# Eleven more rows in each copy, and the leftover pairs as four products in quarters of the array

## The chip, the core and the metric

The kernel runs on one core of one Trainium2 chip. The metric is the device time of one execution in microseconds (us), the median of three runs.

## The reference

Two thousand and forty-eight samples each look up 39 rows of 32 numbers, one from each of 39 tables. A cross network with two layers follows, then a small perceptron. `B` is the number of samples, `F` = 39 the number of fields, `D` = 32 the width.

```python
e = jnp.stack([tbl_0[ids[:, 0]], ..., tbl_38[ids[:, 38]]], axis=1)        # (2048, 39, 32)
conv1   = einsum('bid,bjd,ijk->bkd', e, e, W1.reshape(39, 39, 128))
hidden1, final1 = conv1[:, :64], conv1[:, 64:]
conv2   = einsum('bid,bjd,ijk->bkd', e, hidden1, W2.reshape(39, 64, 128))
z = concatenate([final1, conv2], axis=1).sum(axis=2)                       # (2048, 192)
h = maximum(concatenate([z, dense_ctx], axis=1) @ W_top1 + b_top1, 0.0)
h = maximum(h @ W_top2 + b_top2, 0.0)
y = h @ W_top3
```

The change concerns `hidden1`. Its products e[i] * e[j] are symmetric, so 39 * 40 / 2 = 780 pairs of fields are enough, each with the sum of its two weights.

## The kernel before

The samples go in 16 tiles of 128, each tile in two chunks of 64 samples (32 chunks). Until about 150 us the kernel looks up the sixteen small tables on TensorE (one-hot matmuls, L515) and the others by gathers of POOL (L390). The looked-up rows of a tile lie in `emb`, with samples in the partitions. SyncE spills them to the DRAM tensor `xt`, with fields as rows (`spill`, L294 to L320: six transfers `xt<-emb`, and `xt<-xt`, which repeats the first 19 fields behind the last). Then it loads them back, several times over, with fields in the partitions (`load_copy`, L331 to L342).

A **copy** holds the fields of one chunk in a rotated order. One row is 64 samples x 32 = 2048 numbers, 8 KB. Copies 0 to 3 hold three rotations of the 39 fields each, in 117 partitions, where rotation g lies in every third partition from g (`[g::THIRDS]`); copy 4 holds two rotations in 78 partitions, the others cleared once (L799). Each rotation is one transfer of 39 rows, so a chunk takes 14 transfers. `ROTATION` (L74) is chosen so that the seven products of `PRODUCTS` (L33), (0,4), (0,1), (0,2), (1,2), (0,3), (1,3), (2,3), meet each pair of fields once. Product (0,4) has the 39 squares and the 39 pairs at the one distance left over; the six others have 117 pairs each.

The work of a chunk is seven steps, one for each product:

- VectorE (`multiply`, L739 to L758) multiplies two copies slice by slice. A copy has four slices of 512 columns, and a step makes four products of 117x512 in two *banks*. Each bank fills one place of the ring `blocks`, which has four places. In the last two chunks one instruction makes both products of a bank (L752).
- TensorE (`hidden_step`, L417 to L427) multiplies each product by the pair weights `w_pairs` and adds into `hidden`: 117 rows by 64 columns, the two products of a bank in the left and right half of the array's columns. A matmul in f32 shows as two passes in the trace.
- ScalarE sorts `hidden` at the last step (L585, L591), VectorE transposes it (L779), and TensorE contracts it with the fields (`gram_group`, L449), then with `W2` and the second half of `W1` (`final_sums`, L466 and L471), and runs the perceptron (L481 to L498). These stand between the steps of the following chunks, in an order written out by hand in the `pair_body` of each engine.

The order around the change: VectorE runs three steps ahead of TensorE in its program (`AHEAD`), held by the semaphore `hid_pairs` of the ring; TensorE waits on `multiplied` for each bank. Copies 0 to 3 have two buffers each, copy 4 has one. SyncE issues the loads of a chunk in the order 0, 4, 1, 2, 3, each as soon as the last product with that buffer's old content is made (`multiplied`), and puts the three parts of the next tile's spill before copies 4, 2 and 3 of every second chunk. A tile's loads wait for its whole spill (L325). All of these are on SyncE's one queue.

Of the kernel before, what the change touches and what calls it, by code (L numbers as in the profile page):

```python
# [28 lines left out]
SLICE = HALF * D  # L29
COLS = Q * SLICE  # L30
THIRDS = 3
ROWS = THIRDS * F
PRODUCTS = [(0, 4), (0, 1), (0, 2), (1, 2), (0, 3), (1, 3), (2, 3)]  # L33
STEPS = len(PRODUCTS)
LAST = STEPS - 1
# [38 lines left out]
ROTATION = [(0, 0, 0), (1, 2, 5), (4, 10, 12), (15, 19, 18)]  # L74
LEFT, = set(range(1, F // 2 + 1)) - {min((ROTATION[v][g] - ROTATION[u][g]) % F, (ROTATION[u][g] - ROTATION[v][g]) % F)
                                     for u, v in PRODUCTS if v < 4 for g in range(THIRDS)}
ROTATION.append((0, LEFT))
COPIES = len(ROTATION)

AGAIN = max(r for rs in ROTATION for r in rs)  # L80
XROWS = F + AGAIN


BANKS = 2
PAIR = [(0, 2), (1, 3)]
RING = 4
AHEAD = 3

NEMB = 2
COPY_USES = [[t for t, uv in enumerate(PRODUCTS) if u in uv] for u in range(COPIES)]  # L90
LOAD_ORDER = sorted(range(COPIES), key=lambda u: COPY_USES[u][0])

# [3 lines left out]
def since(count, first):  # L96
    return count >= first
# [6 lines left out]
def build(nc, dense, ids, hot_ids, hot_rows, stack_c, tables, pairs, finals, layers, xt, hot_t, hot_kept_rows, y_out):  # L104
    with ExitStack() as ctx:
        def sb(name, shape, dt):
            return ctx.enter_context(nc.sbuf_tensor(name, shape, dt))
# [6 lines left out]
        turned = sb("turned", [P, 2, PLACES, GS], F32)  # L114
        gst = [turned[:, u] for u in range(2)]
        copies = sb("copies", [P, 2 * COPIES - 1, COLS], F32)
        x_copy = [[copies[0:ROWS, 4 * s + u if u < 4 else 8, :] for s in range(2 if u < 4 else 1)] for u in range(COPIES)]
        blocks = sb("blocks", [P, 2 * RING, SLICE], F32)
        xdiag = sb("xdiag", [P, HALF, GM], F32)
        arena = sb("arena", [P, (FH + F1) * 2 * P], F32)  # L120
# [9 lines left out]
        w_pairs = sb("w_pairs", [P, STEPS, HID + HALF_HID], F32)  # L130
# [8 lines left out]
        rows = sb("rows", [P, 2, TILES, 2, D], F32)  # L139
# [1 line left out]
        stack = sb("stack", [P, D], BF16)  # L141


        w_mirrored = xdiag[:, :, :].rearrange("p a b -> p (a b)")[0:ROWS, 0:STEPS * (HID + HALF_HID)].rearrange("p (t k) -> p t k", t=STEPS)
        hot_table = [weights[0:HOT_P, n % TABLES * PART_WORDS:n % TABLES * PART_WORDS + 3 * HOT_C[n] * D].rearrange("p (c s d) -> p s c d", c=HOT_C[n], s=3)
                     for n in range(N_HOT)]
        upper = [weights[0:HOT_P, n % TABLES * PART_WORDS:n % TABLES * PART_WORDS + 3 * HOT_C[n] * D].bitcast(BF16).rearrange(
# [12 lines left out]
        hidden = ctx.enter_context(nc.psum_tensor("hidden", [P, 2, BANKS, 512], F32))  # L160
# [26 lines left out]
        w1_loaded = sem("w1_loaded")  # L187
# [31 lines left out]

        SPILLS = 2 * len(PARTS) - 1  # L220
        N_GROUPS = len(GROUPS)
        PAIRS_A_CHUNK = STEPS * BANKS
        PAIRS_A_TILE = 2 * PAIRS_A_CHUNK
        GATHERS = F - N_HOT
        FIRST_SPILLED = [10, 12, 13]
        FIRST_LOADED = 14
        AT_ONCE = 12

        def pairs_done(chunk, t, bank):

            return PAIRS_A_CHUNK * chunk + BANKS * t + bank + 1

        def gram_places(k, chunk, j):

# [18 lines left out]

        def loads_done(u, tile, k):

            return 16 * len(ROTATION[u]) * (tile + 1 if len(x_copy[u]) == 2 else 2 * tile + k + 1)

        @block.sync
        def _(sp):
            sp.dma_start(ids_tile[0][:, :], ids_t[0]).then_inc(ids_loaded[0], 16)  # L260
            sp.dma_start(hot_in, hot_ids.rearrange("n b -> (n b)").rearrange("(p t) -> p t", p=P)).then_inc(hot_in_loaded, 16)
            sp.dma_start(w_pairs[0:ROWS, :, :], pairs[0]).then_inc(w1_loaded, 16)
            sp.dma_start(w_mirrored, pairs[1]).then_inc(w1_loaded, 16)
            sp.wait_ge(hot_cast, 1)
            sp.dma_start(hot_t.rearrange("n b -> (n b)").rearrange("(p t) -> p t", p=P), hot_narrow).then_inc(hot_stored, 16)
# [65 lines left out]
            def load_copy(p, u, k, v):  # L331
                chunk = 4 * p + 2 * u + k
                ahead = len(x_copy[v])
                if since(chunk, ahead):
                    sp.wait_ge(multiplied, pairs_done(chunk - ahead, COPY_USES[v][-1], BANKS - 1))
                elif v == 4:
                    sp.wait_ge(cleared, 3)
                elif chunk == 1:
                    sp.wait_ge(hot_looked, COPIES_FREE)
                for g, r in enumerate(ROTATION[v]):  # L340
                    sp.dma_start(x_copy[v][k % ahead][g::THIRDS, :],  # L341
                                 xt[u, r:r + F, k, :]).then_inc(copied[v][k % ahead], 16)  # L342

            def first_tile():
                for n in range(N_HOT):
# [24 lines left out]
            for tile in range(TILES):  # L370
                p, u = tile // 2, tile % 2
# [43 lines left out]
        def _(pe):  # L415

            def hidden_step(k, chunk, t):  # L417
                if t == 0 and since(chunk, 2):
                    pe.wait_ge(hid_turned, 2 * chunk - 2)
                for bank in range(BANKS):  # L420
                    pe.wait_ge(multiplied, pairs_done(chunk, t, bank))
                    for c in range(2):
                        at = 2 * ((PAIRS_A_CHUNK * k + BANKS * t + bank) % RING) + c
                        mm = nc.tensor.matmul(hidden[64 * c:64 * c + 64, k % 2, bank, :],  # L424
                                              w_pairs[0:ROWS, t, bank * HALF_HID:bank * HALF_HID + HID],
                                              blocks[0:ROWS, at, :], start=(t == 0), stop=(t == LAST))
                    mm.then_inc(hid_pairs, 1)  # L427

            def gram_group(k, chunk, j):
# [147 lines left out]
        def _(act):  # L577
# [130 lines left out]
                    if j // 2 + 5 < N_HOT:  # L708
                        load_table(j // 2 + 5)
            copy_rows(LOOKUPS - 1)  # L710
            act.wait_ge(cleared, 3)
            pair_body(0, True)
            act.wait_ge(mlp_loaded, 16)
            for p in range(1, PAIRS):
# [9 lines left out]
        def _(dve):  # L724
# [11 lines left out]
            def two_slices(tile, bank):  # L736
                return tile[:, :].rearrange("p (c b n) -> p c b n", c=2, b=BANKS)[:, :, bank, :]

            def multiply(p, k, t):  # L739
                chunk = 4 * p + k  # L740
                u, v = PRODUCTS[t]
                for w in (u, v):
                    if COPY_USES[w][0] == t:
                        dve.wait_ge(copied[w][k % len(x_copy[w])], loads_done(w, 2 * p + k // 2, k % 2))
                for bank in range(BANKS):
                    n = PAIRS_A_CHUNK * k + BANKS * t + bank
                    if since(chunk, 1) or n >= RING:
                        dve.wait_ge(hid_pairs, pairs_done(chunk, t, bank) - RING)
                    at = 2 * (n % RING)
                    a, b = x_copy[u][k % len(x_copy[u])], x_copy[v][k % len(x_copy[v])]  # L750
                    if chunk >= CHUNKS - 2:
                        op = nc.vector.tensor_tensor(blocks[0:ROWS, at:at + 2, :], two_slices(a, bank),  # L752
                                                     two_slices(b, bank), ALU.mult)
                    else:
                        for c, q in enumerate(PAIR[bank]):
                            cols = slice(q * SLICE, (q + 1) * SLICE)
                            op = nc.vector.tensor_tensor(blocks[0:ROWS, at + c, :], a[:, cols], b[:, cols], ALU.mult)  # L757
                    op.then_inc(multiplied, 1)  # L758

            def copy_gram2(chunk, j):  # L760
# [35 lines left out]
            nc.vector.memset(arena[:, (FH - 1) * 2 * P:], 0.0).then_inc(cleared, 1)  # L796
            dve.wait_ge(hot_in_loaded, 16)
            nc.vector.tensor_copy(hot_narrow, hot_in).then_inc(hot_cast, 1)
            nc.vector.memset(x_copy[4][0], 0.0).then_inc(cleared, 1)  # L799
            dve.wait_ge(w1_loaded, 32)  # L800
            nc.vector.tensor_tensor(w_pairs[0:ROWS, :, :], w_pairs[0:ROWS, :, :], w_mirrored, ALU.add).then_inc(w_ready, 1)
            dve.wait_ge(w_ready, 1)
            nc.vector.memset(xdiag[:, :, :], 0.0).then_inc(cleared, 1)
            def split(n):
# [18 lines left out]
            dve.wait_ge(cleared, 3)  # L823
            dve.wait_ge(hot_consts_loaded, 32)
            split(0)
            split(1)
# [52 lines left out]
def layouts(W1, W2, W_top1, b_top1, W_top2, b_top2, W_top3, dense):  # L879
# [13 lines left out]
    pairs = np.zeros((2, ROWS, STEPS, HID + HALF_HID), "float32")  # L893
    for t, (u, v) in enumerate(PRODUCTS):
        for g in range(min(len(ROTATION[u]), len(ROTATION[v]))):
            for i in range(F):
                a, b = (i + ROTATION[u][g]) % F, (i + ROTATION[v][g]) % F
                for side, row in enumerate([w1[a, b], w1[b, a]][0:1 if a == b else 2]):
                    pairs[side, THIRDS * i + g, t, 0:HID] = row[0:HID]
                    pairs[side, THIRDS * i + g, t, HID:] = row[0:HALF_HID]  # L900

    fin2 = np.zeros((FH, P, CONV2), "float32")
    fin2.reshape(FH * P, CONV2)[0:F * HID] = W2
# [3 lines left out]
    for c in range(4):  # L907
        n, n_top = len(range(c, F, 4)), len(range(c, TOP, 4))
# [12 lines left out]
    rows = np.zeros((4, SLOT, TILES // 4, P), "float32")  # L921
# [28 lines left out]
```

## Time and profile before

| what | value |
|---|---|
| median of 3 runs | 871.07 us (870.41 to 874.74) |
| profiled execution | 874.35 us |
| its span, first to last instruction | 872.2 us |
| busy share of PE, DVE, ACT, POOL | 94%, 88%, 69%, 51% |
| mean granted clock of TensorE | 0.988 of 2.4 GHz |

The span is what the views divide. The profiled execution has 2.15 us around its span, and lies 3.3 us above the median. PE is TensorE, PEld its weight loads, DVE VectorE, ACT ScalarE, POOL GpSimd and SP SyncE; an SPq line is a transfer's issue on SyncE's queue. DMA shares count sixteen engines as one. A kilobyte in the views of DMA issues is 1024 bytes.

### The profile page before, as it was taken

How to read it: one execution, taken by the hardware profiler on the slowest of the kernel's cores; microseconds unless marked ns; L12 is line 12 of the kernel's file. 1: busy time of each engine (PE TensorE's matmuls, PEld its weight loads, DVE VectorE, ACT ScalarE, POOL GpSimd, SP SyncE). 2: the span in 40 equal slices, each digit the busy share in tenths (PEclk: the TensorE clock that was granted, in tenths of full speed). 3: DMA queues.
4: the chain of work that ended last, by engine and by line, in shares of the span. 5: the costliest groups of instructions: out<-in, count | busy, mean ns of one | idle time of the engine just before them, and what ended most of it. 6: DMA issues, size and time to landing. Idle time of an engine off the chain costs nothing.

```text
span 872.2 us, 17074 instructions
## 1 busy us (share of the span) xinstructions
PE 824.2 (94%) x6232; PEld 490.2 (56%) x6232; DVE 771.6 (88%) x1340; ACT 602.2 (69%) x1587; POOL 443.1 (51%) x388
## 2 busy tenths in 40 slices
PE   1999899887999999999999999999999999999997
PEld 0566555222646564746474656565656565656576
DVE  5999899996889999999899999999999999999841
ACT  1334323386787878787878787878787878787871
POOL 5788840754464656565656564656565656200000
PEclk9999999998999999999999999999999999999988
DMA  4366776798898988888988888888888888888200
GB/s 132 134 145 147 191 237 203 182 265 241 256 242 248 254 250 239 246 243 241 243 251 244 264 242 247 240 235 247 252 242 240 252 245 246 237 257 269 81 1 1
DMA packets 143112, 188.29 MB, mean 216 GB/s; under 512 B 112363, under 2 KB 120763, under 8 KB 125045
## 3 DMA queue, kind: packets, MB, share of 16 engines
q1 hardware_dynamic: 128228, 178.40, 70.1%
q0 software_dynamic: 12288, 6.32, 5.1%
q10 hardware_dynamic: 2512, 2.49, 0.9%
q8 instruction: 49, 0.80, 0.4%
q14 instruction: 35, 0.28, 0.1%
HBM read 172.92 MB, written 19.21 MB: 220 GB/s over the span
## 4 chain that ended last, share of the span: by engine, by line
PE 52%; DVE 31%; DMA 9%; issue 3%; SPq 3%; ACT 1%; DVEq 0%; ACTq 0%
PE hidden L424 24%; DVE blocks L757 18%; PE sums L449 8%; PE sums L466 7%; DMA copies<-xt 7%; PE hidden L515 4%; DVE arena L820 3%; DVE copies L820 3%; DVE turned L820 3%; PE sums L491 3%; SPq L341 3%; PE sums L471 2%; DVE turned L779 2%; PE sums L481 2%; PE sums L483 1%
## 5 line engine op out<-in xcount | busy, mean ns | idle before, releaser
L390 POOL DMA_INDIRECT emb<-in_tbl,ids_tile x384 | 442.9, 1153 | 311.6 <-PE hidden L424 209.1
L757 DVE TENSOR_TENSOR blocks<-copies 117x512 f32<-117x512 f32 x840 | 519.7, 687 | 50.3 <-PE hidden L424 23.5
L424 PE MATMUL hidden<-blocks,w_pairs 117*64 117x512 f32 x1792 | 426.5, 603 | 14.7 <-DVE blocks L757 11.4
L614 ACT ACTIVATE arena<-sums 64x480 f32<-64x480 f32 (+2 forms) x936 | 293.7, 314 | 132.6 <-PE sums L449 100.3
L424 PEld LDWEIGHTS hidden<-blocks,w_pairs 117*64 117x64 f32 x1792 | 149.9, 136 | 215.6 <-DVE blocks L757 90.9
L449 PEld LDWEIGHTS sums<-xdiag,turned 64*103 64x103 f32 x2000 | 99.8, 169 | 77.9 <-issue 28.7
L602 ACT ACTIVATE xdiag<-turned 32x468 f32<-32x468 f32 (+1 forms) x256 | 118.8, 464 | 4.0 <-DVE turned L733 0.9
L449 PE MATMUL sums<-xdiag,turned 64*103 64x78 f32 x2000 | 113.8, 259 | 0.9
L585 ACT ACTIVATE hid_high<-hidden 32x512 f32<-32x512 f32 x128 | 75.3, 589 | 11.7 <-PE hidden L424 9.8
L466 PE MATMUL sums<-arena,weights 128*128 128x128 f32 x640 | 79.7, 280 | 0.0
L466 PEld LDWEIGHTS sums<-arena,weights 128*128 128x128 f32 x640 | 73.8, 192 | 2.4
L515 PE MATMUL hidden<-arena,weights 125*96 125x512 bf16 (+1 forms) x208 | 47.0, 382 | 18.4 <-DVE arena L820 18.2
L684 ACT ACTIVATE act<-hidden 96x896 bf16<-96x896 f32 x16 | 14.6, 913 | 52.1 <-PE hidden L515 52.1
L515 PE MATMUL hidden<-turned,weights 125*96 125x384 bf16 (+1 forms) x212 | 45.6, 371 | 4.0 <-DVE turned L820 4.0
L820 DVE TENSOR_SCALAR arena<-blocks,row_number 125x1024 bf16<-125x1024 int16 (+1 forms) x104 | 41.1, 468 | 7.6 <-DMA blocks<-hot_t 6.0
L820 DVE TENSOR_SCALAR turned<-blocks,row_number 125x896 bf16<-125x896 int16 (+1 forms) x106 | 41.3, 460 | 4.7 <-PE hidden L515 4.7
L515 PEld LDWEIGHTS hidden<-arena,weights 125*96 125x96 bf16 x208 | 25.5, 127 | 34.9 <-issue 19.1
L684 ACT ACTIVATE hid_high<-hidden 96x1024 bf16<-96x1024 f32 x16 | 16.3, 1020 | 41.5 <-PE hidden L515 41.5
L733 DVE STREAM_TRANSPOSE turned<-emb 128x1248 f32<-128x1248 f32 x16 | 39.4, 2462 | 0.0
L591 ACT ACTIVATE hidden<-hidden 32x512 f32<-32x512 f32 x64 | 36.2, 566 | 1.4
L515 PEld LDWEIGHTS hidden<-turned,weights 125*96 125x96 bf16 x212 | 25.9, 127 | 19.1 <-issue 5.1
L752 DVE TENSOR_TENSOR blocks<-copies 117x1024 f32<-117x1024 f32 x28 | 32.4, 1217 | 4.5 <-PE hidden L424 4.5
(49 smaller groups left out, 470.9 us busy)
## 6 DMA issues: line engine op xcount, KB each, us to landing
copies<-xt SPq DMA_DIRECT2D x448, 312.0 KB
blocks<-hot_t SPq DMA_DIRECT2D x16, 500.0 KB
emb<-in_tbl,ids_tile POOLq DMA_INDIRECT x384
xt<-emb SPq DMA_DIRECT2D x32, 152.0 KB
xt<-xt SPq DMA_DIRECT2D x16, 304.0 KB
hot_kept_rows<-rows SPq DMA_DIRECT2D x8, 480.0 KB, 9.7
emb<-hot_kept_rows SPq DMA_DIRECT2D x15, 256.0 KB, 6.2
xt<-emb SPq DMA_DIRECT2D x32, 104.0 KB
```

The costliest lines, as they stand in the source:

```text
L390: pool.indirect_dma_start(out=emb[u][:, f * D:(f + 1) * D], out_offset=None, in_=tables[f], in_offset=bass.IndirectOffsetOnAxis(ap=ids_til ...
L424: mm = nc.tensor.matmul(hidden[64 * c:64 * c + 64, k % 2, bank, :], w_pairs[0:ROWS, t, bank * HALF_HID:bank * HALF_HID + HID], blocks[0:RO ...
L449: mm = nc.tensor.matmul(into[0:GS, half, r * GM:(r + 1) * GM], gst[k // 2][rows, 2 * place + k % 2, :], xdiag[rows, place, :], start=True, ...
L466: mm = nc.tensor.matmul(fin_conv2, w_fin2[:, n, :], gram2[:, n, cols], start=(n == 0), stop=(n == FH - 1))
L515: mm = nc.tensor.matmul(hidden[0:3 * D, j % 2, bank, skip:512], upper[n][:, c, :], hot_ones[j][:, c, bank * 512 + skip:(bank + 1) * 512], ...
L585: op = nc.scalar.activation(hid_high[32 * q:32 * q + 32, :], hidden[32 * other:32 * other + 32, k % 2, bank, :], ACT.Copy)
L591: op = nc.scalar.activation(hidden[rows, k % 2, 0, :], hidden[rows, k % 2, 1, :], ACT.Copy)
L602: op = nc.scalar.activation(xdiag[rows, places, q % 2 * F:(q % 2 + 1) * F], gst[k // 2][rows, 2 * places.start + k % 2:2 * places.stop:2, ...
L614: op = nc.scalar.activation(out[:, :, cols].rearrange("p h (u b) -> p h u b", u=2), g[rows, i], ACT.Copy)
L733: nc.vector.transpose(gst[u][:, :, HID:GS].rearrange("p r f -> p f r"), emb[u][:, :].rearrange("p (f d) -> p f d", d=D)).then_inc(xt_ready, 1)
L757: op = nc.vector.tensor_tensor(blocks[0:ROWS, at + c, :], a[:, cols], b[:, cols], ALU.mult)
L820: nc.vector.tensor_scalar(hot_ones[j][:, c, skip:], hot_index[n][:, h * HALF_B + skip:(h + 1) * HALF_B], row_number[0:HOT_P, at + c:at + c ...
```

## The change

Copies 0 to 3 now fill 128 partitions. The three rotations lie one behind another in 39 partitions each, and 11 further rows follow: fields 14 to 24 in copies 0 and 1, fields 3 to 13 in copies 2 and 3. Where both copies of a product have the same eleven, it makes eleven squares: products (0,1) and (2,3) take 22 squares so. The other 17 squares and the 39 pairs at the left-over distance are 56 pairs, in 64 partitions: copy 4 is loaded into partitions 64 to 127 alone, in runs of 17, 36 and 11 rows, and meets the upper half of copy 0.

Step 0 then makes two products of 64 rows and 1024 columns: the two slices of bank 0 go to partitions 0 to 63 of one ring place, those of bank 1 to partitions 64 to 127 of the same place. TensorE multiplies the four 64x512 products in the four quarters of the array (two halves of rows, two of columns), after one wait for both. A chunk has 13 ring places in place of 14. The clear of copy 4 goes, and its first load waits for nothing. The weights are laid out anew.

```diff
-ROWS = THIRDS * F
+HALF_ROWS = P // 2
...
-ROTATION.append((0, LEFT))
-COPIES = len(ROTATION)
...
+EXTRA = P - THIRDS * F
+TAIL = THIRDS * F
+EXTRAS = [14, 14, 3, 3]
+
+RUNS = [[(g * F, r, F) for g, r in enumerate(rs)] + [(TAIL, EXTRAS[u], EXTRA)] for u, rs in enumerate(ROTATION)]
+RUNS.append([(HALF_ROWS, 25, 17), (2 * F + 3, 3 + LEFT, F - 3), (TAIL, F - 2, EXTRA)])
+COPIES = len(RUNS)
...
-        PAIRS_A_CHUNK = STEPS * BANKS
+        PAIRS_A_CHUNK = 1 + LAST * BANKS
...
-                elif v == 4:
-                    sp.wait_ge(cleared, 3)
-                elif chunk == 1:
+                elif chunk == 1 and v < 4:
                     sp.wait_ge(hot_looked, COPIES_FREE)
-                for g, r in enumerate(ROTATION[v]):
-                    sp.dma_start(x_copy[v][k % ahead][g::THIRDS, :],
-                                 xt[u, r:r + F, k, :]).then_inc(copied[v][k % ahead], 16)
+                for at, r, n in RUNS[v]:
+                    sp.dma_start(x_copy[v][k % ahead][at:at + n, :], xt[u, r:r + n, k, :]).then_inc(copied[v][k % ahead], 16)
...
+                if t == 0:
+                    pe.wait_ge(multiplied, pairs_done(chunk, 0, 0))
+                    for bank in range(BANKS):
+                        rows = slice(HALF_ROWS * bank, HALF_ROWS * (bank + 1))
+                        for c in range(2):
+                            at = 2 * (PAIRS_A_CHUNK * k % RING) + c
+                            mm = nc.tensor.matmul(hidden[64 * c:64 * c + 64, k % 2, bank, :],
+                                                  w_pairs[rows, 0, bank * HALF_HID:bank * HALF_HID + HID],
+                                                  blocks[rows, at, :], start=True, stop=False)
+                    mm.then_inc(hid_pairs, 1)
+                    return
...
-                                              w_pairs[0:ROWS, t, bank * HALF_HID:bank * HALF_HID + HID],
-                                              blocks[0:ROWS, at, :], start=(t == 0), stop=(t == LAST))
+                                              w_pairs[:, t, bank * HALF_HID:bank * HALF_HID + HID],
+                                              blocks[:, at, :], start=False, stop=(t == LAST))
...
+                a, b = x_copy[u][k % len(x_copy[u])], x_copy[v][k % len(x_copy[v])]
+                if t == 0:
+                    n = PAIRS_A_CHUNK * k
+                    if since(chunk, 1):
+                        dve.wait_ge(hid_pairs, pairs_done(chunk, 0, 0) - RING)
+                    at = 2 * (n % RING)
+                    for bank in range(BANKS):
+                        op = nc.vector.tensor_tensor(blocks[HALF_ROWS * bank:HALF_ROWS * (bank + 1), at:at + 2, :],
+                                                     two_slices(a[HALF_ROWS:, :], bank), two_slices(b[HALF_ROWS:, :], bank), ALU.mult)
+                    op.then_inc(multiplied, 1)
+                    return
...
-            nc.vector.memset(x_copy[4][0], 0.0).then_inc(cleared, 1)
...
-            nc.vector.tensor_tensor(w_pairs[0:ROWS, :, :], w_pairs[0:ROWS, :, :], w_mirrored, ALU.add).then_inc(w_ready, 1)
+            nc.vector.tensor_tensor(w_pairs[:, :, :], w_pairs[:, :, :], w_mirrored, ALU.add).then_inc(w_ready, 1)
```

## Rows read from the trace of the kernel before

**Rows 1.** The page, parts 1 and 2: busy times, and DMA in forty slices.

```profile
PE 824.2 (94%) x6232; PEld 490.2 (56%) x6232; DVE 771.6 (88%) x1340; ACT 602.2 (69%) x1587; POOL 443.1 (51%) x388
...
DMA  4366776798898988888988888888888888888200
```

**Rows 2.** The page, part 4: the chain that ended last, by engine and line.

```profile
PE 52%; DVE 31%; DMA 9%; issue 3%; SPq 3%; ACT 1%; DVEq 0%; ACTq 0%
```

**Rows 3.** The chain in order of time, 440 to 540 us: start, us, what.

```profile
440.00 0.34 PE sums L498 x4
440.34 3.58 PE hidden L424 x16
...
458.34 4.92 DVE blocks L757 x8
...
483.04 0.34 PE sums L498 x4
...
526.08 0.34 PE sums L498 x4
```

**Rows 4.** The waits, 222 to 800 us: total, times, longest.

```profile
DVE blocks L757 <- DMA copies<-xt: 16.4, 16, 2.5
```

**Rows 5.** The tile `copies`, whole run: durations in ns (min/median/max), first and last start.

```profile
L341 SPq DMA_DIRECT2D copies<-xt x448: 720/729/10277, 101.0 to 804.0; - x150
...
L799 DVE MEMSET copies<- x1: 1765/1765/1765, 5.0 to 5.0; 117x2048 f32 x1
```

**Rows 6.** The timeline of SP and DVE, 428 to 470 us: start, us, what.

```profile
429.37 12.24 SPq L341 DMA_DIRECT2D copies<-xt  x13
...
439.19 1.90 DVE L757 TENSOR_TENSOR blocks<-copies 117x512 f32<-117x512 f32 x3 [0.61 <-DMA copies<-xt]
...
447.98 9.20 SPq L313 DMA_DIRECT2D xt<-emb  x2
...
465.82 2.47 SPq L341 DMA_DIRECT2D copies<-xt  x3
```

**Rows 7.** The DMA queues, 440 to 447 us: packets, MB, share of 16 engines.

```profile
q1 hardware_dynamic: 272, 1.68, 79.6%
```

**Rows 8.** Windows, 222 to 800 us: busy times, then clock, DMA share, GB/s.

```profile
222.00:800.00 578.00, 573.69 (x4547) 345.51 (x4548) 533.99 (x860) 466.90 (x1262) 308.67 (x282) 1.00 0.87 247
```

**Rows 9.** The DMA queues, 110 to 112 us, then 103.2 to 104 us.

```profile
q1 hardware_dynamic: 60, 0.25, 31.1%
...
q1 hardware_dynamic: 42, 0.23, 82.1%
```

**Rows 10.** The page, part 6: DMA issues with their number and size.

```profile
copies<-xt SPq DMA_DIRECT2D x448, 312.0 KB
blocks<-hot_t SPq DMA_DIRECT2D x16, 500.0 KB
```

**Rows 11.** The waits, 150 to 222 us.

```profile
DVE blocks L757 <- DMA copies<-xt: 4.3, 3, 2.7
```

**Rows 12.** The timeline of DVE from 790 us, and of SP from 797 us.

```profile
791.25 2.46 DVE L733 STREAM_TRANSPOSE turned<-emb 128x1248 f32<-128x1248 f32 x1
793.93 4.63 DVE L752 TENSOR_TENSOR blocks<-copies 117x1024 f32<-117x1024 f32 x4 [0.22 <-PE hidden L424]
...
821.97 0.70 DVE L779 STREAM_TRANSPOSE turned<-hid_high 128x512 f32<-128x512 f32 x1
...
823.20 4.59 DVE L752 TENSOR_TENSOR blocks<-copies 117x1024 f32<-117x1024 f32 x4
...
797.87 6.91 SPq L341 DMA_DIRECT2D copies<-xt  x9
```

**Rows 13.** The timeline of PE, 486.6 to 487.2 us, at a change of the array's split.

```profile
486.37 0.60 PE L424 MATMUL hidden<-blocks,w_pairs 117*64 117x512 f32 x2
486.89 0.50 PE L449 MATMUL sums<-xdiag,turned 64*103 64x78 f32 x6
```

More of the change, by code:

```diff
@@ L76 @@
                                      for u, v in PRODUCTS if v < 4 for g in range(THIRDS)}
-ROTATION.append((0, LEFT))
-COPIES = len(ROTATION)
-AGAIN = max(r for rs in ROTATION for r in rs)
+EXTRA = P - THIRDS * F
[4 more added lines that the diff above has]
+COPIES = len(RUNS)
+AGAIN = max(r + n for runs in RUNS for _, r, n in runs) - F
 XROWS = F + AGAIN
@@ L116, in build @@
         copies = sb("copies", [P, 2 * COPIES - 1, COLS], F32)
-        x_copy = [[copies[0:ROWS, 4 * s + u if u < 4 else 8, :] for s in range(2 if u < 4 else 1)] for u in range(COPIES)]
+        x_copy = [[copies[:, 4 * s + u if u < 4 else 8, :] for s in range(2 if u < 4 else 1)] for u in range(COPIES)]
         blocks = sb("blocks", [P, 2 * RING, SLICE], F32)
@@ L141, in build @@
         stack = sb("stack", [P, D], BF16)
-        w_mirrored = xdiag[:, :, :].rearrange("p a b -> p (a b)")[0:ROWS, 0:STEPS * (HID + HALF_HID)].rearrange("p (t k) -> p t k", t=STEPS)
+        w_mirrored = xdiag[:, :, :].rearrange("p a b -> p (a b)")[:, 0:STEPS * (HID + HALF_HID)].rearrange("p (t k) -> p t k", t=STEPS)
         hot_table = [weights[0:HOT_P, n % TABLES * PART_WORDS:n % TABLES * PART_WORDS + 3 * HOT_C[n] * D].rearrange("p (c s d) -> p s c d", c=HOT_C[n], s=3)
@@ L227, in build, with pair_of @@
         AT_ONCE = 12
+        def pair_of(t, bank):
+            return 1 + BANKS * (t - 1) + bank if t else 0
         def pairs_done(chunk, t, bank):
-            return PAIRS_A_CHUNK * chunk + BANKS * t + bank + 1
+            return PAIRS_A_CHUNK * chunk + pair_of(t, bank) + 1
         def gram_places(k, chunk, j):
@@ L254, in loads_done @@
         def loads_done(u, tile, k):
-            return 16 * len(ROTATION[u]) * (tile + 1 if len(x_copy[u]) == 2 else 2 * tile + k + 1)
+            return 16 * len(RUNS[u]) * (tile + 1 if len(x_copy[u]) == 2 else 2 * tile + k + 1)
         @block.sync
@@ L261, in _ @@
             sp.dma_start(hot_in, hot_ids.rearrange("n b -> (n b)").rearrange("(p t) -> p t", p=P)).then_inc(hot_in_loaded, 16)
-            sp.dma_start(w_pairs[0:ROWS, :, :], pairs[0]).then_inc(w1_loaded, 16)
+            sp.dma_start(w_pairs[:, :, :], pairs[0]).then_inc(w1_loaded, 16)
             sp.dma_start(w_mirrored, pairs[1]).then_inc(w1_loaded, 16)
@@ L422, in hidden_step @@
                     for c in range(2):
-                        at = 2 * ((PAIRS_A_CHUNK * k + BANKS * t + bank) % RING) + c
+                        at = 2 * ((PAIRS_A_CHUNK * k + pair_of(t, bank)) % RING) + c
                         mm = nc.tensor.matmul(hidden[64 * c:64 * c + 64, k % 2, bank, :],
-                                              w_pairs[0:ROWS, t, bank * HALF_HID:bank * HALF_HID + HID],
-                                              blocks[0:ROWS, at, :], start=(t == 0), stop=(t == LAST))
+                                              w_pairs[:, t, bank * HALF_HID:bank * HALF_HID + HID],
+                                              blocks[:, at, :], start=False, stop=(t == LAST))
                     mm.then_inc(hid_pairs, 1)
@@ L710, in _ @@
             copy_rows(LOOKUPS - 1)
-            act.wait_ge(cleared, 3)
+            act.wait_ge(cleared, 2)
             pair_body(0, True)
@@ L744, in multiply @@
                         dve.wait_ge(copied[w][k % len(x_copy[w])], loads_done(w, 2 * p + k // 2, k % 2))
+                a, b = x_copy[u][k % len(x_copy[u])], x_copy[v][k % len(x_copy[v])]
[9 more added lines that the diff above has]
+                    return
                 for bank in range(BANKS):
-                    n = PAIRS_A_CHUNK * k + BANKS * t + bank
+                    n = PAIRS_A_CHUNK * k + pair_of(t, bank)
                     if since(chunk, 1) or n >= RING:
@@ L749, in multiply @@
                     at = 2 * (n % RING)
-                    a, b = x_copy[u][k % len(x_copy[u])], x_copy[v][k % len(x_copy[v])]
                     if chunk >= CHUNKS - 2:
-                        op = nc.vector.tensor_tensor(blocks[0:ROWS, at:at + 2, :], two_slices(a, bank),
-                                                     two_slices(b, bank), ALU.mult)
+                        op = nc.vector.tensor_tensor(blocks[:, at:at + 2, :], two_slices(a, bank), two_slices(b, bank), ALU.mult)
                     else:
@@ L756, in multiply @@
                             cols = slice(q * SLICE, (q + 1) * SLICE)
-                            op = nc.vector.tensor_tensor(blocks[0:ROWS, at + c, :], a[:, cols], b[:, cols], ALU.mult)
+                            op = nc.vector.tensor_tensor(blocks[:, at + c, :], a[:, cols], b[:, cols], ALU.mult)
                     op.then_inc(multiplied, 1)
@@ L821, in indices_to_ones @@
                                             row_number[0:HOT_P, at + c:at + c + 1], None, ALU.is_equal).then_inc(ones_ready, 1)
-            dve.wait_ge(cleared, 3)
+            dve.wait_ge(cleared, 2)
             dve.wait_ge(hot_consts_loaded, 32)
@@ L892, in layouts, with place @@
     W2 = W2.reshape(F, HID, CONV2)[ORDER].reshape(F * HID, CONV2)
-    pairs = np.zeros((2, ROWS, STEPS, HID + HALF_HID), "float32")
+    pairs = np.zeros((2, P, STEPS, HID + HALF_HID), "float32")
+    def place(row, t, a, b):
+        for side, weight in enumerate([w1[a, b], w1[b, a]][0:1 if a == b else 2]):
+            pairs[side, row, t, 0:HID] = weight[0:HID]
+            pairs[side, row, t, HID:] = weight[0:HALF_HID]
     for t, (u, v) in enumerate(PRODUCTS):
-        for g in range(min(len(ROTATION[u]), len(ROTATION[v]))):
+        for g in range(THIRDS if t else 0):
             for i in range(F):
[L897 to L900, printed above, removed]
+                place(g * F + i, t, (i + ROTATION[u][g]) % F, (i + ROTATION[v][g]) % F)
+        if t and EXTRAS[u] == EXTRAS[v]:
+            for m in range(EXTRA):
+                place(TAIL + m, t, EXTRAS[u] + m, EXTRAS[v] + m)
+    for i in range(F):
+        if i >= HALF_ROWS - F:
+            place(F + i, 0, i, i)
+        place(2 * F + i, 0, i, i if i < 3 else (i + LEFT) % F)
+    for i in range(3):
+        place(TAIL + i + 2, 0, i + LEFT, i)
+    pairs[:, 0:HALF_ROWS, 0] = pairs[:, HALF_ROWS:, 0]
     fin2 = np.zeros((FH, P, CONV2), "float32")
```

## The prediction

> **What bounds the kernel now.** I read the page first. TensorE is busy for 94% of the span and VectorE for 88%, and the DMA line stands at 8 and 9 from the ninth of forty slices to the last three [rows 1]: three resources are nearly full at once, and no share decides between them. The chain that ended last is PE 52%, DVE 31%, DMA 9% [rows 2]. In order of time it repeats every 43.04 us (the four matmuls of L498 at 440.00, 483.04 and 526.08), which is one tile of two chunks, 21.52 us a chunk; in it the pieces of L424 and L449 follow each other nearly without a gap, with a stretch of eight VectorE multiplies (4.92 us) in the place of some [rows 3]. So TensorE sets the pace, VectorE comes close behind.
>
> The waits say how far DMA is from that. Over 222 to 800 us VectorE waited 16.4 us for the copies, in 16 places, the longest 2.5 us [rows 4]. The copies come just in time. Are they early because the queue has room, or is it full? SyncE's issues tell: an issue of L341 takes 0.73 us as a median but up to 10.3 us [rows 5], and the two spills at 447.98 took 9.20 us to issue [rows 6]. An issue that blocks its engine that long finds the queue full. The view of the DMA queues from 440 to 447 us, where only copies are in flight beside a few gathers, gives the reason: queue q1 keeps 79.6% of 16 engines busy, which is 13 engines (13/16 = 81%) [rows 7]. Over 222 to 800 us the mean is 0.87 with gathers and spills [rows 8]. Thirteen engines are full, three are nearly idle.
>
> **How many engines a transfer gets** is what this forecast rests on. A copy's transfer has 39 rows of 8 KB and keeps 13 engines busy; the indices' broadcast has 125 rows of 4 KB, and from 110 to 112 us, when no copy is in flight, q1 is at 31.1% of 16, which is 5 engines [rows 7, 9]. 13 divides 39 and 5 divides 125. In 103.2 to 104.0 us both kinds are in flight, and together they make 82.1%, 13 engines again [rows 9]: the five are among the thirteen, so transfers of few engines fall on the same, first engines. 17 rows have no divisor but 1 and 17, so I expect such a transfer on one engine, and on one that every other copy uses too. 36 rows should get 12, 11 rows 11.
> The Trainium skill says so outright (DMA: Bandwidth & Descriptors, Why a DMA increments its semaphore by 16 and not by 1): the largest number up to 16 that divides the slowest dimension of both sides, the lowest-numbered engines on the hardware queues, and 127 partitions on a single engine. By that rule, the trace agrees for 39 rows (79.6%) and 125 rows (31.1%); no run here shows a count without a divisor yet.
>
> **The change part by part.**
> Loads. Before, a chunk has 14 transfers (448 in all [rows 10]) of three rows an engine: 42 rows on each of 13 engines. After, copies 0 to 3 have three runs of 39 and one of 11 each, so 4 x (9 + 1) = 40 rows on the first engine; copy 4 adds 17 (the whole run), 3 (36 over 12) and 1: 61 rows on the first engine, 44 on the ten behind it, and 576 rows in place of 546 in all.
> Price of a row. In company: q1 moved 1.68 MB in 7.00 us [rows 7], 205 rows, so 13 x 7.00/205 = 0.444 us. Nearly alone: 0.25 MB in 2.0 us on five engines [rows 9] is 25 GB/s an engine, 0.33 us a row. These are the two ends. The rest of a chunk (spills, gathers, gaps) is 21.52 - 42 x 0.444 = 2.9 us.
> The first engine works at 61 rows while the others have 44, so they are idle for 17/61 = 28% of the time. The mixed rate is 0.72/0.444 + 0.28/0.33 = 2.47 rows a us, 0.405 us a row: 61 x 0.405 + 2.9 = 27.6 us a chunk, 6.1 more than now. I take this value, since the first engine meets both kinds of time; the ends are 61 x 0.33 + 2.9 = 23.0 and 61 x 0.444 + 2.9 = 30.0.
> Who feels it: chunks 3 to 31, 29 chunks; the first VectorE waits for copies come after 150 us (three, 4.3 us) [rows 11], and the loads of chunks 0 and 1 lie under the lookups. At the end there is room: the last copy is issued by 804.8 and read at about 825.5 (third multiply of the row at 823.20) [rows 12], 21 us, where in a bound chunk it takes 9.8 (issue 429.37, read 439.19 after a wait for it) [rows 6]; 11 to 12 us of the delay vanish there. So 29 x 6.1 - 12 = +165 us.
> SyncE issues 19 transfers a chunk in place of 14. At 0.82 us each (three in 2.47) [rows 6] that is 15.6 us plus some 3 of spills: below 27.6, hidden behind the first engine. It waits for a full queue longer; behind its wait stand the spills of the next tile, which only wait in the same queue.
> TensorE, step 0. 16 passes (two steps) take 3.58 us [rows 3], so a step takes 1.79. Its four products go to four quarters: if all four overlap, 0.9; if only two at a time, as now, 1.79. The trace has pairs in column halves (L424) and in row halves (L449), no four. I take 0.9 for the gain, 0.9 x 32 = 29 us of TensorE time, and it is worth nothing while the copies come at 27.6 us. The array's split changes before and after step 0 as well; the last pair before a change starts at 486.37, a pair takes 0.43, and L449 begins at 486.89, so a change costs 0.09 us [rows 13], two more a chunk 6 us in all, off the path too.
> The Trainium skill says of this (TensorEngine Tiling (Array Packing), Key Properties) that changing the tiling mode drains the array; charged at a matmul's whole 0.59 us it would eat the gain (2 x 0.59 against 0.9), which the 0.09 of the trace does not bear out.
> VectorE. Step 0 was four multiplies of 512 (eight in 4.92 us, 0.615 each, 2.46 us) [rows 3]; it becomes two of 1024 elements in 64 rows, 1.16 each by the last chunks (four in 4.63) [rows 12]: 2.3 us. Gain 0.1 us a chunk, nothing on the path. Both are now waited for by one step of TensorE: its start waits for the second product, 0.6 us later than now; the ring holds four other products meanwhile.
> Start: a clear of copy 4 goes (1.77 us at 5.0 us [rows 5]), the weights have 128 rows. Both lie 95 us ahead of the first copy: nothing.
>
> **The sum**, against the profiled execution: 872.2 of span plus 2.15 around it is 874.35; plus 165 is 1039. The median of the runs is 871.07, 3.3 lower, so 1036 us. By the ends of the price: 23.0 a chunk gives 1.5 x 29 - 12 = +32, 903 us; 30.0 gives 8.5 x 29 - 12 = +235, 1106 us.
>
> **The rivals.**
> A, the 17 rows are spread. Then the first engines have 45 to 46 rows: 22.9 to 23.3 us a chunk, 1.4 to 1.8 more, 897 to 909, say 903 us. Against it: 39 rows never use 14 or more engines, 125 rows only five.
> B, faster. The 17 rows are spread and contiguous runs land quicker than every third row: below (20.8 - 2.9)/45.5 = 0.39 us a row the copies fall off the path. Then TensorE's chunk of 21.52 less 0.9 plus 0.2 gives 20.8 (VectorE is at 40.5 us of 43.04 a tile: 56 x 0.615, one transpose of 2.46, four of 0.7 and some 0.9 of small work [rows 3, 12], so not yet the bound), 0.7 x 32 = 22 us, 850 us. For it: the alone price is 0.33. Against: the divisor.
> C, no change to within 4 us (0.5%, about what a measurement of this kernel tells): the same spread with a price near 0.41, so that five rows in a hundred more and TensorE's gain cancel, 871 us.
> D, slower still. Contiguous runs collide where they land: if the two outer runs of 39 go at twice the alone price, the first engine has 24 x 0.66 + 20 x 0.444 + 17 x 0.33 + 2.9 = 33.2 us a chunk, +11.7 x 29 - 12 = +327, 1198 us. No row shows a contiguous run of 39.
> The Trainium skill gives the ground for D (SBUF — State Buffer, Door 1: The DMA port swizzle): partitions 0 to 63 share eight of the sixteen ports, 64 to 127 the others. No run here shows it yet.
>
> **How the numbers follow.** The forecast 0.74, A 0.08, B 0.06, C 0.05, D 0.07. The range takes in the forecast with its two ends and A, from 895 to 1100; B, C and D stay out, 18%. Slower by over 0.5% is the forecast, A and D, 0.89; same 0.05; faster 0.06.
>
> **What would show it.** In the changed kernel's steady chunks the DMA share should fall below 0.87 although the kernel waits for copies, with stretches where q1 keeps about 1/16 of the engines busy; VectorE's waits for the copies should grow from 16.4 to over 100 us, TensorE's clock may fall in the gaps, and the period should be near 55 us a tile. Step 0's eight passes should take about 0.9 us. A share of 0.85 or more with a period near 43 would refute the one-engine reading; a period above 60 with all thirteen engines busy would be D.

## The result, and the profile after

The changed kernel takes 1221.7 us (median of ten runs, 1211.4 to 1227.8) against 871.9 us before: 1.399 times as long, 95% interval 1.393 to 1.404. The forecast was 1036 us, within 895 to 1100. The direction and the place of the loss came as forecast, the size did not: the measured delay is 350 us, more than twice the 165 of the sum. The profiled execution took 1231.8 us, 0.8% above that median; all views of the changed kernel are of this one.

The page of the changed kernel, parts 1 and 2, answers to [rows 1].

```profile
PE 906.0 (74%) x6232; PEld 476.9 (39%) x6232; DVE 768.7 (63%) x1279; ACT 601.8 (49%) x1587; POOL 411.4 (33%) x388
...
PEclk9999967777878898878879887877888888878898
DMA  4557768686877778686868686877868685868700
```

VectorE's busy time hardly changed (768.7 us against 771.6), but its share fell from 88% to 63%. None of the four compute engines is full. The DMA line is lower than before and goes up and down. TensorE's mean granted clock was 0.988 before and is 0.85 in this execution. One chunk shows it: TensorE is idle from 348.8 us, is granted 1.00 until 351 and 0.50, the 1.2 GHz level, from 352 to 365 us; step 0, from 357.4 us on, and the next steps run at that level, and from 366 us it is granted 1.00 again. The chain that ended last, part 4 of the page, has changed hands [rows 2]:

```profile
DMA 48%; DVE 24%; SPq 15%; PE 6%; issue 5%; ACT 1%; ACTq 0%; DVEq 0%
DMA copies<-xt 45%; DVE blocks L783 15%; SPq L348 13%; PE hidden L532 3%; DMA xt<-emb 3%; SPq L322 3%; DVE copies L845 2%; DVE turned L845 2%; DVE arena L845 2%; DVE turned L805 2%; DMA blocks<-hot_t 1%; PE sums L483 1%; PE sums L508 0%; DMA hot_t<-turned 0%; PE sums L466 0%
```

The copies are 45% of it, and their issues another 13%. TensorE is 6% of it, so its lower clock accounts for little of the loss. The waits of VectorE from 300 to 1100 us (total, times, longest), where [rows 4] had 16.4 us over 578 us:

```profile
DVE blocks L769 <- DMA copies<-xt: 166.4, 24, 10.4
DVE blocks L783 <- DMA copies<-xt: 140.7, 60, 4.6
```

L769 is step 0, L783 the other steps. Step 0 waits for copies 0 and 4 in each of 24 chunks, 6.9 us on the mean. The same stretch as a window (clock, DMA share and GB/s are the last three):

```profile
300.00:1100.00 800.00, 594.14 (x4156) 302.12 (x4153) 489.49 (x750) 424.53 (x1151) 271.50 (x274) 0.84 0.75 168
```

The DMA share is 0.75 where it was 0.87, and the rate 168 GB/s where it was 247 [rows 8]: fewer engines work, although everything waits for them. Now the DMA queues over two stretches of one chunk, 346 to 350 us and 365.2 to 366.6 us:

```profile
q1 hardware_dynamic: 127, 0.79, 81.9%
...
q1 hardware_dynamic: 7, 0.04, 7.1%
```

In the first, thirteen engines are at work (13/16 = 81%). In the second about one is (1/16 = 6%): five rows of 8 KB in 0.071 x 16 x 1.4 = 1.59 us of packet time, 0.32 us a row, the price of a row nearly alone. The other engines have run dry because nothing new is issued. SyncE stands in the issue of two spills:

```profile
340.13 26.40 SPq L322 DMA_DIRECT2D xt<-emb  x2
```

The timeline of VectorE over the same chunk shows who waits for that:

```profile
354.85 2.46 DVE L769 TENSOR_TENSOR blocks<-copies 64x1024 f32<-64x1024 f32 x2 [10.13 <-DMA copies<-xt]
359.73 2.50 DVE L783 TENSOR_TENSOR blocks<-copies 128x512 f32<-128x512 f32 x4 [2.42 <-DMA copies<-xt]
363.33 2.53 DVE L783 TENSOR_TENSOR blocks<-copies 128x512 f32<-128x512 f32 x4 [1.11 <-DMA copies<-xt]
```

Step 0 waited 10.13 us, and the copies of the next two steps came late as well. The first-engine picture of the forecast is there to be seen. It shows most plainly early in the run, where copy 4's second load, 64 rows issued from 172.79 us, is the only copy on the queue. All DMA from 178.2 to 180.05 us:

```profile
DMA packets 84, 0.06 MB, mean 32 GB/s; under 512 B 78, under 2 KB 78, under 8 KB 78
```

Beside 78 small packets of the spill these are six rows in 1.85 us, 0.31 us each, one behind the other: the end of the 17 rows, on one engine.

What the forecast did not have is in the first of the two stretches above: thirteen engines moved 0.79 MB in 4.00 us, 96 rows, so a row took 13 x 4.00/96 = 0.54 us. Before, it was 0.444 [rows 7].

The transposes of `emb`, one for each of 16 tiles, give the pace of a run (min/median/max in ns, then first and last start in us). Here the changed kernel's:

```profile
L750 DVE STREAM_TRANSPOSE turned<-emb x16: 2458/2467/2478, 146.1 to 1132.0; 128x1248 f32<-128x1248 f32 x16
```

(1132.0 - 146.1)/15 = 65.7 us a tile. The same line of the kernel before runs from 147.1 to 791.2, 42.9 us a tile. This mean over 15 tiles, the slower start included, serves for all runs below.

### The profile page after: what moved, and what is told of

It reads as the page before. It is cut to its first block, busy times and chain, and to the rows that moved or that the text cites. A ratio compares the mean times of both kernels' runs of the same rounds, so it can differ in the third digit from the quotient of the medians.

```text
span 1229.7 us, 17172 instructions
## 1 busy us (share of the span) xinstructions
PE 906.0 (74%) x6232; PEld 476.9 (39%) x6232; DVE 768.7 (63%) x1279; ACT 601.8 (49%) x1587; POOL 411.4 (33%) x388
## 4 chain that ended last, share of the span: by engine, by line
DMA 48%; DVE 24%; SPq 15%; PE 6%; issue 5%; ACT 1%; ACTq 0%; DVEq 0%
DMA copies<-xt 45%; DVE blocks L783 15%; SPq L348 13%; PE hidden L532 3%; DMA xt<-emb 3%; SPq L322 3%; DVE copies L845 2%; DVE turned L845 2%; DVE arena L845 2%; DVE turned L805 2%; DMA blocks<-hot_t 1%; PE sums L483 1%; PE sums L508 0%; DMA hot_t<-turned 0%; PE sums L466 0%
## 5 line engine op out<-in xcount | busy, mean ns | idle before, releaser
L396 POOL DMA_INDIRECT emb<-in_tbl,ids_tile x384 | 411.2, 1071 | 662.2 <-PE hidden L441 468.7
L783 DVE TENSOR_TENSOR blocks<-copies 128x512 f32<-128x512 f32 x720 | 446.2, 687 | 165.8 <-DMA copies<-xt 161.0
L441 PE MATMUL hidden<-blocks,w_pairs 128*64 128x512 f32 x1536 | 444.6, 705 | 106.9 <-DVE blocks L783 98.1
L441 PEld LDWEIGHTS hidden<-blocks,w_pairs 128*64 128x64 f32 x1536 | 118.2, 152 | 386.7 <-DVE blocks L783 289.1
L769 DVE TENSOR_TENSOR blocks<-copies 64x1024 f32<-64x1024 f32 x64 | 78.2, 1222 | 239.5 <-DMA copies<-xt 196.2
L432 PE MATMUL hidden<-blocks,w_pairs 64*64 64x512 f32 x256 | 50.9, 873 | 183.6 <-DVE blocks L769 183.6
L466 PEld LDWEIGHTS sums<-xdiag,turned 64*103 64x103 f32 x2000 | 104.0, 176 | 87.6 <-issue 45.6
L466 PE MATMUL sums<-xdiag,turned 64*103 64x78 f32 x2000 | 118.1, 265 | 1.5
L432 PEld LDWEIGHTS hidden<-blocks,w_pairs 64*64 64x64 f32 x256 | 9.2, 168 | 190.0 <-issue 165.4
```

The costliest lines, as they stand in the source:

```text
L396: pool.indirect_dma_start(out=emb[u][:, f * D:(f + 1) * D], out_offset=None, in_=tables[f], in_offset=bass.IndirectOffsetOnAxis(ap=ids_til ...
L466: mm = nc.tensor.matmul(into[0:GS, half, r * GM:(r + 1) * GM], gst[k // 2][rows, 2 * place + k % 2, :], xdiag[rows, place, :], start=True, ...
L769: op = nc.vector.tensor_tensor(blocks[HALF_ROWS * bank:HALF_ROWS * (bank + 1), at:at + 2, :], two_slices(a[HALF_ROWS:, :], bank), two_slic ...
L783: op = nc.vector.tensor_tensor(blocks[:, at + c, :], a[:, cols], b[:, cols], ALU.mult)
```

## The experiments

Two theories could make the loads dear. **One engine**: the run of 17 rows sits on the first engine, which then has 61 rows a chunk. **Landing place**: the runs of 39 in neighbouring partitions cost more a row than those in every third partition. A rival to the second: the lagging engine throws the others out of step, and that makes rows dear wherever they land. All ratios are against the kernel before on the same chip.

### 17 rows as 16 and 1

```diff
-RUNS.append([(HALF_ROWS, 25, 17), (2 * F + 3, 3 + LEFT, F - 3), (TAIL, F - 2, EXTRA)])
+RUNS.append([(HALF_ROWS, 25, 16), (HALF_ROWS + 16, 41, 1), (2 * F + 3, 3 + LEFT, F - 3), (TAIL, F - 2, EXTRA)])
```

> The run of 17 rows of copy 4 goes as 16 rows and 1 row; all else as changed. If the 17 rows sat on one engine and rows are also dearer for where they land (0.53 to 0.55 us each), the first engine has 46 rows instead of 61: 46 x 0.54 + 3.9 = 28.7 us a chunk against some 33.2 now, about 1090 us. If rows are dear only because one engine lags and the others fall out of step with it, the row goes back to 0.42 us and the time to about 930 us. If one engine for the 17 rows was never the case, 1222 us as now.

Measured 1088.6 us, 1.248 (1.240 to 1.256). The split gains 133 us, so one engine is real, and most of the loss stays, as the 1090 us of the landing place expected: the rival, which gave 930, falls.

```profile
L750 DVE STREAM_TRANSPOSE turned<-emb x16: 2458/2468/2479, 147.6 to 1001.7; 128x1248 f32<-128x1248 f32 x16
```

56.9 us a tile.

### Runs of 39 in every third partition

```diff
+                    rows = slice(at // F, TAIL, THIRDS) if v < 4 and n == F else slice(at, at + n)
-                    sp.dma_start(x_copy[v][k % ahead][at:at + n, :], xt[u, r:r + n, k, :])...
+                    sp.dma_start(x_copy[v][k % ahead][rows, :], xt[u, r:r + n, k, :])...
...
-                place(g * F + i, t, ...)
+                place(THIRDS * i + g, t, ...)
```

> Changed kernel with the runs of 39 rows of copies 0 to 3 landing in every third partition, as before the change; the weights of steps 1 to 6 follow, and step 0 multiplies pairs that are not the reference's. The 17 rows stay one run. If the landing place makes rows dear, they are at 0.42 us again and the first engine's 61 rows give 27.6 to 29.5 us a chunk: 1036 to 1115 us. If the lagging engine makes them dear, no change from 1222 us.

Measured 1125.5 us, 1.290 (1.285 to 1.295): 96 us better than the change, 10 us above the upper end expected. The pace:

```profile
L751 DVE STREAM_TRANSPOSE turned<-emb x16: 2453/2463/2476, 147.3 to 1032.0; 128x1248 f32<-128x1248 f32 x16
```

(1032.0 - 147.3)/15 = 59.0 us a tile.

### Both

> Both edits together: 17 rows as 16 and 1, and runs of 39 in every third partition (step 0 multiplies pairs that are not the reference's). One engine and landing place together explain everything: 46 x 0.42 + 3.9 = 23.2 us a chunk, 905 to 930 us. If something else of the change costs (five more transfers a chunk, the wait of step 0), clearly more than 930 us.

Measured 968.1 us, 1.111 (1.104 to 1.117). The two repairs give 254 us together, where the single ones gave 133 and 96: they do not get in each other's way. But it is 38 us above the upper end expected, so they do not explain everything. The waits of VectorE for the copies, 300 to 800 us, show where the rest is:

```profile
DVE blocks L784 <- DMA copies<-xt: 90.3, 47, 3.8
DVE blocks L784 <- PE hidden L442: 4.4, 5, 2.1
DVE blocks L770 <- DMA copies<-xt: 0.2, 1, 0.2
```

Step 0 (L770) hardly waits for copies any more; the other steps do. The pace, (886.4 - 148.1)/15 = 49.2 us a tile:

```profile
L751 DVE STREAM_TRANSPOSE turned<-emb x16: 2453/2464/2477, 148.1 to 886.4; 128x1248 f32<-128x1248 f32 x16
```

### The landing place alone, in the kernel before

```diff
-                    sp.dma_start(x_copy[v][k % ahead][g::THIRDS, :],
+                    sp.dma_start(x_copy[v][k % ahead][g * F:(g + 1) * F, :],
...
-                    pairs[side, THIRDS * i + g, t, ...]
+                    pairs[side, g * F + i, t, ...]
```

> The kernel before with one thing changed: each rotation of 39 rows lands in 39 partitions one behind another, weights laid out to match. If the landing place makes rows dear, 42 rows at about 0.54 us and 3.9 give 26.6 us a chunk, about 1018 us. If the lagging engine does, 871 us as before.

Measured 1014.1 us, 1.164 (1.158 to 1.171). The same 42 rows, the same 14 transfers; only the partitions differ, with the weights to match, and it costs 143 us. Its window and its pace:

```profile
300.00:800.00 500.00, 439.32 (x3218) 247.32 (x3216) 380.04 (x618) 330.84 (x897) 229.19 (x219) 0.94 0.87 200
```

```profile
L733 DVE STREAM_TRANSPOSE turned<-emb x16: 2457/2464/2482, 147.1 to 926.7; 128x1248 f32<-128x1248 f32 x16
```

The DMA share is 0.87 as before the change, the rate 200 GB/s instead of 247. In these runs a share that stays with a rate that falls is the mark of a dear row, and a share that falls the mark of one engine: over the same window the changed kernel has 0.75, 0.86 with the 17 rows split, and 0.74 with third partitions alone.

### One engine alone, in the kernel before

```diff
-                    sp.dma_start(x_copy[v][k % ahead][g::THIRDS, :],
-                                 xt[u, r:r + F, k, :]).then_inc(copied[v][k % ahead], 16)
+                    for i, n in [(0, 17), (17, 22)] if v == 4 and g == 0 else [(0, F)]:
+                        sp.dma_start(x_copy[v][k % ahead][THIRDS * i + g:THIRDS * (i + n):THIRDS, :],
+                                     xt[u, r + i:r + i + n, k, :]).then_inc(copied[v][k % ahead], 16)
```

> The kernel before with one thing changed: the first 39 rows of copy 4 go as two transfers of 17 and 22 rows, to the same places. If 17 rows sit on one engine, that engine has 36 + 17 + 2 + 3 = 58 rows a chunk instead of 42: 58 x 0.42 + 3.9 = 28.3 us a chunk, about 1060 us. If they spread, one more transfer is all that changes: 871 to 880 us.

Measured 1006.9 us, 1.154 (1.148 to 1.160). One transfer of 39 rows cut into 17 and 22, to the same places, costs 134 us. It is less than the 1060 expected, which charged every row at 0.42. The window:

```profile
300.00:800.00 500.00, 446.61 (x3266) 233.73 (x3262) 385.49 (x626) 337.79 (x912) 225.80 (x222) 0.96 0.73 202
```

```profile
L734 DVE STREAM_TRANSPOSE turned<-emb x16: 2458/2462/2474, 147.7 to 921.2; 128x1248 f32<-128x1248 f32 x16
```

Nearly the rate of the run before, 202 GB/s, but at a share of 0.73: the two causes side by side. With 51.6 us a tile and 2 x 2.9 for the rest, a row of the first engine takes (51.6 - 5.8)/116 = 0.395 us. The forecast's mixed price was 0.405.

### Both repairs without the eleven rows

```diff
+                    if v < 4 and n == EXTRA and since(chunk, 2):
+                        continue
```

> Both repairs, and the runs of eleven rows of copies 0 to 3 loaded for the first two chunks alone (later chunks keep those rows, and step 0 multiplies other pairs: the output is not the reference's). If the eleven rows are what is left of the loss, the first engine has 42 rows again: 84 x 0.45 + 7 = 45 us a tile against 49.8, about 900 us. If copy 4 in one half of the partitions or the step itself is, no change from 968 us.

Measured 897.4 us, 1.027 (1.023 to 1.031). So 71 of the 96 us that were left belong to the eleven extra rows of each copy, four rows and four transfers a chunk for the first engine. What remains, 26 us, is all in the pace:

```profile
L753 DVE STREAM_TRANSPOSE turned<-emb x16: 2452/2470/2476, 147.0 to 819.1; 128x1248 f32<-128x1248 f32 x16
```

(819.1 - 147.0)/15 = 44.8 us a tile, 1.9 more than before, a row price of (44.8 - 5.8)/84 = 0.46 us. What makes it so was not separated; copy 4 still lands in neighbouring partitions here.

### What the quarters are worth: no loads after the first two chunks

```diff
+                if since(chunk, 2):
+                    return
                 for at, r, n in RUNS[v]:
```

and the same in the kernel before, with the counts that VectorE and SyncE wait for held at those of the first two chunks. Then the changed one with the 17 rows split as well.

> Kernel before whose copies are loaded for the first two chunks alone; all later chunks compute with those (the output is not the reference's). If the copies were on the path before, it is 10 to 25 us faster than 871 us (the waits for copies after 222 us were 16.4 us); if they were only just in time, 865 to 871 us.

> Changed kernel whose copies are loaded for the first two chunks alone; all later chunks compute with those (the output is not the reference's). No loads, so the engines alone set the pace. If quarters of the array are worth what TensorE's step 0 shows (0.9 us a chunk less), it is 20 to 29 us faster than the kernel before without loads, unless VectorE (40.5 us a tile) becomes the bound, then about 10 us. If the two views of the array cost as much at each change, the same time.

> The changed kernel without later loads, and the run of 17 rows as 16 and 1 (copies are loaded for the first two chunks alone, so the output is not the reference's). The tiles go at 42.3 us as without the split, since no load is on the path; the wait of 19 us for the first load of copy 4 at 162 us gets shorter by the 12 rows or so that the first engine no longer has, so 855 to 862 us against 870. If the start wait has another cause, 870 us.

Measured: before without loads 861.0 us, 0.988 (0.984 to 0.991). Changed without loads 869.8, 0.997 (0.995 to 1.000). With the split 862.1, 0.987 (0.984 to 0.990). The kernel before came out as expected, the split one at the upper end of its range. None of the three outcomes named for the changed one came: it is 9 us slower than the kernel before without loads. So the engines alone give the changed kernel no lead. The timeline of TensorE in the second of these shows that the quarters do what they say:

```profile
501.33 1.09 PE L434 MATMUL hidden<-blocks,w_pairs 64*64 64x512 f32 x8
502.35 1.94 PE L443 MATMUL hidden<-blocks,w_pairs 128*64 128x512 f32 x8
```

The eight passes of step 0 (L434) take 1.09 us, the eight of another step (L443) 1.94, and the next step starts 1.02 us after step 0, so the four products overlap: about 0.8 us saved of the 1.79 of [rows 3]. The transposes at two tiles eleven apart, first of this kernel, then of the kernel before without loads:

```profile
282.58 2.47 DVE L752 STREAM_TRANSPOSE turned<-emb 128x1248 f32<-128x1248 f32 x1
...
747.79 2.46 DVE L752 STREAM_TRANSPOSE turned<-emb 128x1248 f32<-128x1248 f32 x1
```

```profile
262.93 2.47 DVE L735 STREAM_TRANSPOSE turned<-emb 128x1248 f32<-128x1248 f32 x1
...
736.50 2.46 DVE L735 STREAM_TRANSPOSE turned<-emb 128x1248 f32<-128x1248 f32 x1
```

42.29 us a tile against 43.05: of some 1.6 us that TensorE saves in two chunks, 0.76 arrive. Part 4 of the two pages points to why, again first the changed one:

```profile
DVE 42%; PE 25%; ACT 23%; issue 7%; DMA 2%; SPq 1%; DVEq 0%; ACTq 0%
```

```profile
PE 64%; DVE 28%; ACT 4%; issue 3%; DMA 1%; DVEq 0%; ACTq 0%
```

TensorE falls from 64% of the chain to 25%, and VectorE and ScalarE take its place. The little that arrives, some 10 us over the tiles, is lost at the start, where step 0 of the second chunk waits:

```profile
181.14 2.46 DVE L771 TENSOR_TENSOR blocks<-copies 64x1024 f32<-64x1024 f32 x2 [19.11 <-issue]
```

The changed kernel's own timeline shows it too:

```profile
148.42 12.47 DVE L783 TENSOR_TENSOR blocks<-copies 128x512 f32<-128x512 f32 x20
183.21 2.46 DVE L769 TENSOR_TENSOR blocks<-copies 64x1024 f32<-64x1024 f32 x2 [22.32 <-issue]
```

The view names no releaser for the 22.32 us before step 0 of the second chunk. That step needs the second load of copy 4. SyncE issues it at 172.8 us, and at 152.9 in the kernel before; first the changed kernel:

```profile
172.79 1.42 SPq L348 DMA_DIRECT2D copies<-xt  x3
```

```profile
152.91 1.56 SPq L341 DMA_DIRECT2D copies<-xt  x2
```

The loads of chunk 1 and the transfers of looked-up rows behind them stand before it on SyncE's queue. With both repairs the second tile starts 33 us after the first, as before the change, and with the change 55: the start is lost to the same two causes. Splitting the 17 rows took 7.7 us off the kernel without loads.

## Why the forecast was wrong, by its own steps

**One engine for 17 rows: right.** The six rows one behind the other, the kernel with the split (-133 us) and the one with 17 rows put in (+134 us) show it from both sides. The Trainium skill's rule (DMA: Bandwidth & Descriptors, Why a DMA increments its semaphore by 16 and not by 1) agrees with the traces here: one engine for the 17 rows, 81.9% of sixteen, thirteen, for runs of 39.

**The price of a row in company: the step that failed.** "In company ... 0.444 us" was read from runs in every third partition and carried over to runs of 39 in neighbouring ones. There a row took 0.54 us (346 to 350 us of the changed kernel), and the placement alone costs 143 us in the kernel before. That contiguous runs are dear where they land was rival D, which had 0.07 and was kept out of the range; that they collide there, as D has it, is not shown. Its time came near (1198 against 1222 us) in part by luck: D charged two thirds of the rows of 39 at 0.66 us; the runs show about 0.54 for all of them in company. The table gives each run's first-engine price, from the tile's time less 2 x 2.9 us:

| run | rows a chunk on the first engine | us a tile | us a row |
|---|---|---|---|
| before, every third partition | 42 | 42.9 | 0.44 (TensorE also sets this pace) |
| 17 rows put in | 58 | 51.6 | 0.39 |
| changed | 61 | 65.7 | 0.49 |
| changed, third partitions | 61 | 59.0 | 0.44 |
| changed, split | 46 | 56.9 | 0.56 |
| before, neighbouring partitions | 42 | 52.0 | 0.55 |
| both repairs | 46 | 49.2 | 0.47 |

A row is cheaper where one engine lags than where all keep pace (0.39 against 0.44, 0.44 against 0.47, 0.49 against 0.56), so a mixture of two prices was right. Neighbouring partitions raise each of these mixed prices (0.44 to 0.55, 0.47 to 0.56, 0.44 to 0.49), but not that of a row alone: 0.31 to 0.32 us in the changed kernel.

**How the two prices were mixed: a slip in the sum.** 17/61 = 28% is a share of the first engine's rows, and the forecast used it as a share of time. By rows, as D counts, its own prices give 44 x 0.444 + 17 x 0.33 + 2.9 = 28.0 us a chunk in place of 27.6, some 12 us in all. With 0.54 for 0.444 this sum gives 32.3 us a chunk, where 65.7 us a tile is 32.9. The delay by it is 10.8 x 29 - 12, about 300 us. (Rival A's upper end has a smaller slip: its 1.8 us a chunk gives 911 us, not 909.)

**The start: put at nothing, measured at 22 us.** The forecast took it to be covered ("the loads of chunks 0 and 1 lie under the lookups"); the second load of copy 4 is not. With 871, 300 and 22 the sum is about 1193 us. Some 30 us of the 1222 are then in no single term; the rows of copy 4 in one half of the partitions, the eleven extra rows of each copy with their transfers and the gaps around the spill are candidates, and were not separated.

**The issues of SyncE: as forecast, though the price was wrong.** An issue to neighbouring partitions takes 0.37 us as a median, not 0.73 to 0.82. What grows is the time that an issue is held up, to 20.5 us for a copy and 26.4 for the pair of spills above. The tile `copies` of the changed kernel (min/median/max in ns):

```profile
L348 SPq DMA_DIRECT2D copies<-xt x608: 217/370/20501, 102.4 to 1153.9; - x152
```

19 issues of 0.37 us are 7 us of a chunk, so their own cost does not set the pace; with cheaper issues the placement alone was slower (1014 us).

**TensorE's gain: the size about right, and worth nothing behind the copies, as forecast.** 0.9 us of a step was forecast and about 0.8 came. Without any load after the first two chunks it is worth 0.76 us a tile; the chain there goes over VectorE and ScalarE. Rival B's 850 us was out of reach: the changed kernel without loads takes 862 to 870.

**What bounded the kernel before: right.** Taking all later loads away brings it from 871.5 to 861.0 us. The copies came just in time, and cost some 10 us. Of the forecast's signs, the lower DMA share (0.75), the stretches on one engine and the waits of VectorE for copies (307 us in 300 to 1100 us) came; the period of 55 us did not (65.7).

Which property of the place makes a row dear stays open. The Trainium skill's port rule (SBUF — State Buffer, Door 1: The DMA port swizzle) would put a run of 39 neighbours on half of the ports where it stays in one half of the partitions, as the first and the third of a copy do, and the direction agrees with the +143 us; but no run here told halves of the partitions from mere neighbourhood. No version made here that loads all its copies beats the kernel before.

## What to carry to other kernels

Before adding rows to a transfer, ask what numbers divide its row count: here 39 rows had thirteen engines and 17 rows one, and the 17 rows fell on an engine that the others use too, so count rows on the first engine and not bytes. A price of a transfer holds for its landing places; reorder partitions, and it has to be measured again. When two prices are mixed, weigh prices by rows and rates by time. When three resources are nearly full, a gain on one is worth little until the next one is looked at, and a cost on another is paid in full.

## What the hardware showed that was not expected

- At the same DMA share of 0.87, all traffic of the kernel before moves at 247 GB/s when its runs of 39 rows of 8 KB go into every third partition, and at 200 GB/s when they go into neighbouring ones.
- Issuing such a transfer takes SyncE 0.37 us instead of 0.73 us as a median when its partitions are neighbours. The tile `copies` of the kernel before with neighbouring partitions (min/median/max in ns), where [rows 5] had 720/729:

```profile
L341 SPq DMA_DIRECT2D copies<-xt x448: 297/371/14213, 100.7 to 936.6; - x150
```

- Eight passes on quarters of the array took 1.09 us where eight on halves took 1.94, and the next step started 1.02 us after the first of them.
